# Routed experts on tokens sorted by expert group, in blocks of 512 rows, with a rebuilt gate stage

**Trace summary.** The page is one execution under the profiler, slowest core; times in us unless marked ns, Lnnn a source line. Parts: engine busy times, 40 slices in busy tenths (PEclk is TensorE's granted clock), DMA queues, the critical chain, the costliest instruction groups (busy, mean ns, idle before and its releaser), DMA issues. The chain is left out here.

```text
span 2147.8 us, 27737 instructions
## 1 busy us (share of the span) xinstructions
PE 1987.9 (93%) x8468; PEld 1485.4 (69%) x8468; DVE 1370.5 (64%) x2360; ACT 1168.5 (54%) x2208; POOL 1388.2 (65%) x1109
## 2 busy tenths in 40 slices
PE   5665899999999999999966999989999999999998
PEld 2332567777777777777645777768888878888886
DVE  5664888888888888888827556145555555555554
ACT  4664788888888888888825233223333333333331
POOL 2555888888888888888810333356766766677762
PEclk7776999999999999999987999999999999999999
DMA  5775423464346434443135221133233322333324
GB/s 186 249 282 202 170 81 118 155 210 151 118 157 216 153 118 157 146 145 117 49 98 198 96 78 50 39 124 97 94 97 98 98 98 84 98 98 98 98 93 156
DMA packets 102766, 277.45 MB, mean 129 GB/s; under 512 B 10720, under 2 KB 12896, under 8 KB 100624
## 3 DMA queue, kind: packets, MB, share of 16 engines
q1 hardware_dynamic: 102672, 276.34, 38.2%
HBM read 223.61 MB, written 52.69 MB: 129 GB/s over the span
## 5 line engine op out<-in xcount | busy, mean ns | idle before, releaser
L1737 POOL TENSOR_TENSOR h_s<-hf,h_s 128x512 fp32r<-128x512 f32 x256 | 331.6, 1296 | 204.3 <-ACT h_s L1708 204.3
L1056 POOL TENSOR_TENSOR y_s<-y_s,hb 128x512 f32<-128x512 f32 x256 | 331.0, 1293 | 147.5 <-DVE hb L1019 142.2
L1708 ACT CAST h_s<-hf 128x512 fp32r<-128x512 f32 x256 | 158.9, 621 | 466.3 <-DVE hf L1758 464.5
L1753 DVE SCALAR_TENSOR_TENSOR rc<-z,cwb 128x512 f32<-128x512 f32 x256 | 177.1, 692 | 328.7 <-PE z L40 328.6
L1046 POOL TENSOR_TENSOR hb<-dt_s,bcs 128x512 f32<-128x512 f32 x256 | 328.6, 1284 | 6.9 <-DMA bcs<-s_bc 6.9
L1014 DVE TENSOR_TENSOR_SCAN da<-da,hb 128x512 f32<-128x512 f32 x256 | 312.7, 1221 | 0.0
L890 PE MATMUL ops<-pt_s,v_s 128*128 128x512 f32 x512 | 264.4, 598 | 1.7 <-ACT pt_s L944 1.6
L1002 DVE TENSOR_REDUCE nmax<-sps 128x1 f32<-128x512 f32 x256 | 176.9, 691 | 125.0 <-PE sps L40 124.1
L932 ACT ACTIVATE p_s<-sps,nmax 128x512 f32<-128x512 f32 x256 | 176.3, 688 | 144.6 <-DVE nmax L1002 144.3
L880 PEld LDWEIGHTS tps<-ident,p_s 128*128 128x128 f32 x1024 | 127.7, 140 | 137.1 <-issue 135.6
L38 PE MATMUL z<-xl,w_s 128*128 128x512 f32 x512 | 200.1, 391 | 8.1 <-POOL w_s L1724 8.1
(11 more groups left out here) (257 smaller groups left out, 4231.1 us busy)
## 6 DMA issues: line engine op xcount, KB each, us to landing
w_n<-in_L_ffn_w SPq DMA_DIRECT2D x129, 256.0 KB, 3.8
bcs<-s_bc SPq DMA_DIRECT2D x64, 512.0 KB, 3.8
wo_s<-s_wo SPq DMA_DIRECT2D x64, 512.0 KB, 4.6
cwb<-s_cw SPq DMA_DIRECT2D x64, 512.0 KB, 3.8
wq_b<-s_wq SPq DMA_DIRECT2D x32, 512.0 KB, 4.2
wq_a<-s_wq SPq DMA_DIRECT2D x30, 512.0 KB, 3.2
s_wo<-halves SPq DMA_DIRECT2D x16, 512.0 KB, 3.0
s_wq<-halves SPq DMA_DIRECT2D x14, 512.0 KB, 3.2
```

The lines of the kernel that those rows point to most:

```text
L1056: pool.tensor_tensor(y, y, hb[:, m % HB], ALU.add).then_inc(m_add, 1)
L1737: pool.tensor_tensor(h_s[:, n, LO], hf[:, n], h_s[:, n, HI].bitcast(F32), ALU.subtract)\
L1753: dve.scalar_tensor_tensor(rc[:, n % 2], zps[n][:], 0.0, cwb[:, u.q, c * T:c * T + T], ALU.max, ALU.mult)\
```

**Old kernel.**

| | us |
|---|---|
| median of 3 runs | 2148.33 (2146.98 to 2150.22) |
| the profiled execution, its own time | 2149.53 |
| its span | 2147.8 |
| TensorE busy | 1987.9 (93%) |
| VectorE busy | 1370.5 (64%) |
| ScalarE busy | 1168.5 (54%) |
| GpSimd busy | 1388.2 (65%) |
| granted TensorE clock, mean | 0.959 |

**Task.**

```python
scores = sigmoid(x @ gate_w.T)                 # 2048 x 32
sb = scores + gate_bias
grp = sb.reshape(T, G, E // G)                 # G = 4 groups, E = 32
group_scores = top_k(grp, 2)[0].sum(-1)
_, gidx = top_k(group_scores, TOPK_G)          # 2 groups of 4
masked = where(group is chosen, grp, -inf)
_, topi = top_k(masked, TOP_K)                 # 8 experts of the 16 left
wsel = scores at topi, scaled to a sum of 2.5
cw = zeros((T, E)); cw[t, topi] = wsel
x_lat = x @ fc1_w.T                            # 512 -> 256
h = relu2(einsum('tl,eil->eti', x_lat, w1)) * cw.T[:, :, None]
y_lat = einsum('eti,eli->tl', h, w2)
routed = y_lat @ fc2_w.T                       # 256 -> 512
shared = relu2(x @ shared_up_w.T) @ shared_down_w.T
out = x_before + shared + routed
```

**Change tried.** The routed experts run on rows sorted by group. The gate stage computes latent and gate logits token by token (`rows`: 256 latents and 32 weights), counts each token's place within its two groups by small matmuls with a triangle of ones, and GpSimd scatters each row twice by indirect DMA into a DRAM table with a region of 2048 rows a group, zeroed during attention. A table names the 11 blocks of 512 rows that hold tokens; blocks that are not needed name a spare block. The expert stage loads a block, transposes latents and weights on TensorE, runs the 8 experts of the block's group, transposes the sum back and stores it as rows. The output stage gathers each token's two rows, adds, transposes and projects them. The sum with the shared expert stays in SBUF (`g.part`), and the host lays the gate-stage weights out, so their transposes go; GpSimd takes their low parts. Stages that were loops are written out.

```diff
@@ attention_and_scan, SyncE @@
+                z, rest = divmod(i - 24, 8)
+                if rest == 0 and 0 <= z < SETS:
+                    sp.dma_start(scr.rows[z * T:(z + 1) * T].rearrange("(p r) (h c) -> p (r h) c", p=P, h=2),
+                                 h.zero[:].unsqueeze(1).to_broadcast([P, 2 * T // P, ROW // 2])).then_inc(rows_st, 16)
+                    sp.dma_start(scr.yr[z * T:(z + 1) * T].rearrange("(p r) (h c) -> p (r h) c", p=P, h=2),
+                                 h.zero[:, 0:P].unsqueeze(1).to_broadcast([P, 2 * T // P, P])).then_inc(rows_st, 16)
...
-def gate_route_shared(nc, dm, g, gate_w, gate_bias, fc1_w, fc2_w, up_w, down_w, scr):
+def gate_and_shared(nc, dm, g, gate_bias, fg_w, fc2_w, up_w, down_w, scr):
...
+            def scatter(b):
+                pool.wait_ge(fx_ok, b * ST + ST)
+                pool.wait_ge(idx_ok, b + 1)
+                pool.wait_ge(cw_ok, b + 1)
+                for s in range(ST):
+                    for a in range(2):
+                        pool.indirect_dma_start(scr.rows, bass.IndirectOffsetOnAxis(g.at[:, a, b * ST + s:b * ST + s + 1], 0),
+                                                rows[:, b % 2, s], None).then_inc(row_st[b % 2], 16)
...
+            for n in range(ITEMS):
+                low(n)
+            for b in range(B):
+                if b:
+                    scatter(b - 1)
                 for j in range(SJ + 1):
                     if j < SJ:
+                        square(b, j)
                     if j:
+                        square_low(b, j - 1)
+            scatter(B - 1)
...
+            def latent(b, s):
...
+                split_matmuls(pe, fx[s % 2][:, 0:ROW], [(xt[:, HI, k, c], xt[:, LO, k, c]) for k in range(KT)],
+                              [(fg_t[:, HI, k], fg_t[:, LO, k]) for k in range(KT)]).then_inc(fx_ps, 1)
...
+            def places(b):
...
+                pe.matmul(fx[0][:, 0:ST * G], tri[:], flat, start=True, stop=False)
+                for d in range(1, ST):
+                    pe.matmul(fx[0][:, d * G:ST * G], ones[:], flat[:, 0:(ST - d) * G], start=False, stop=False)
+                pe.matmul(fx[0][:, 0:ST * G], ones[:], seen[:].rearrange("p s g -> p (s g)"), start=False, stop=True)\
+                    .then_inc(pl_ps, 1)
...
@@ routed_experts @@
-    HALVES = 2
-    TILES = TC * IT
-    ALL = HALVES * E
+    EG = dm.E // G
+    ALL = BLOCKS * EG
+    RAW = 3
+    CW, X0, X1, Y0_, Y1_ = 1, 2, 3, 4, 5
...
+            def load_rows(j):
+                if j >= 2:
+                    sp.wait_ge(t_ps, use(j - 2, 2) + 1)
+                sp.dma_start(xr[:, j % 2], scr.rows[bass.ds(at[j] * T, T)].rearrange("(s p) c -> p s c", p=P)).then_inc(xr_in[j % 2], 16)
...
+            def load_weights(X):
+                j, e = divmod(X, EG)
+                q = X % RAW
+                expert = group[j] * EG + e
+                if X >= RAW:
+                    sp.wait_ge(w1_lo, X - RAW + 1)
+                sp.dma_start(w1_n[:, q], w1[bass.ds(expert, 1)].rearrange("o p a i -> p (o a i)")).then_inc(w1_in[q], 16)
...
+            for X in range(ALL + 1):
+                j, e = divmod(X, EG)
+                for n in range(IT):
+                    if X < ALL:
+                        up(X, n)
+                    if X:
+                        down(X - 1, n)
+                if j + 1 < BLOCKS:
+                    if e == CW:
+                        cw_transpose(j + 1)
+                    if e in (X0, X1):
+                        x_transpose(j + 1, e - X0)
+                if 0 < j < BLOCKS and e in (Y0_, Y1_):
+                    y_transpose(j - 1, e - Y0_)
+            for half in range(2):
+                y_transpose(BLOCKS - 1, half)
...
@@ VectorE of routed_experts @@
+                    dve.scalar_tensor_tensor(rc[:, n], zps[n][:], 0.0, cwb[:, X % RAW], ALU.max, ALU.mult).then_inc(rc_ok, 1)
+                    if X:
+                        dve.wait_ge(hl_ok, t - IT + 1)
+                    dve.wait_ge(rc_ok, t + 1)
+                    dve.scalar_tensor_tensor(hf[:, n], zps[n][:], 0.0, rc[:, n], ALU.max, ALU.mult).then_inc(hf_ok, 1)
+                    if n == 0:
+                        w2_low(X)
...
@@ routed_output @@
+        @block.gpsimd
+        def _(pool):
+            for n in range(TILES):
+                for a in range(2):
+                    pool.indirect_dma_start(yg[:, n, a], None, scr.yr, bass.IndirectOffsetOnAxis(g.at[:, a, n:n + 1], 0))\
+                        .then_inc(y_in[n], 16)
...
@@ laid_out, on the host @@
+    v["gate_fc1"] = by_row(np.concatenate([v["L0_ffn_fc1_w"], v["L0_ffn_gate_w"]], axis=0).T)
+    for name in ("L0_ffn_fc2_w", "L0_ffn_shared_up_w", "L0_ffn_shared_down_w"):
+        v[name] = by_row(v[name].T)
```

More of the change, by code:

```diff
@@ L16 @@
 WQ_KEPT = 2
+G = 4
+RB = 4
+BLOCKS = 11
+ROW = 288
 SPLITS = (5, 14, 23, 32)
@@ L695, in attention_and_scan @@
     LEAD = 6
+    SETS = scr.rows.shape[0] // T
     DA, HB, OB, PB, NB = 2, 7, 7, 9, 4
@@ L1125, in gate_route_shared @@
[L1125 to L1152, removed]
@@ L1153, in gate_route_shared @@
-        xb_in = [ctx.enter_context(nc.semaphore(f"g_xb_in{q}")) for q in range(ST)]
-        part_st = [ctx.enter_context(nc.semaphore(f"g_part_st{q}")) for q in range(ST)]
-        block = ctx.enter_context(nc.Block())
[L1157 to L1161, removed]
+        names = ("fg_in f2_in up_in dn_in w_hi w_lo c_in x_in y_in z_ok var1 std1 sz_ok yt_ps g1 x2_ok var2 std2 xn_ok t_ps "
+                 "xt_hi xt_lo fx_ps fx_ok sc_ok sel_ok pl_ps seen_ok idx_ok cw_ok u_ps r_ok h_ok h_hi h_lo d_ps d_ok chain made "
+                 "tot_ps tab_ok").split()
@@ new lines, in gate_and_shared @@
+        (fg_in, f2_in, up_in, dn_in, w_hi, w_lo, c_in, x_in, y_in, z_ok, var1, std1, sz_ok, yt_ps, g1, x2_ok, var2, std2, xn_ok, t_ps,
+         xt_hi, xt_lo, fx_ps, fx_ok, sc_ok, sel_ok, pl_ps, seen_ok, idx_ok, cw_ok, u_ps, r_ok, h_ok, h_hi, h_lo, d_ps, d_ok, chain, made,
+         tot_ps, tab_ok) = sems = [nc.alloc_semaphore("g_" + n) for n in names]
+        row_st = [nc.alloc_semaphore(f"g_row_st{q}") for q in range(2)]
+        ctx.callback(free_semaphores, nc, sems + row_st)
+        block = ctx.enter_context(nc.Block())
@@ L1178, in _ @@
[L1178 to L1207, removed]
@@ new lines, in _ @@
+            sp.dma_start(g.part[:, 2:4].rearrange("p b s c -> p (b s) c"), down_w).then_inc(dn_in, 16)
+            sp.dma_start(f2_n[:], fc2_w).then_inc(f2_in, 16)
+            sp.wait_ge(x_in, 16)
+            load_x(1)
+            for b in range(1, B):
+                sp.wait_ge(yt_ps, b * ST)
+                sp.wait_ge(y_in, b * 16)
+                load_y(b)
+                if b + 1 < B:
+                    sp.wait_ge(w_lo, F2)
+                    sp.wait_ge(x_in, (b + 1) * 16)
+                    load_x(b + 1)
@@ L1212, in _, with low @@
+            for q in range(2):
+                sp.wait_ge(row_st[q], 16 * 2 * ST * (B // 2))
         @block.gpsimd
         def _(pool):
-            pool.sem_inc(h_lo, 4)
-            pool.memset(lower[:], 1.0).then_inc(low0, 1)
-            pool.wait_ge(low0, 1)
-            pool.affine_select(out=lower[:], in_=lower[:], compare_op=ALU.is_gt, fill=0.0, base=0,
-                               pattern=[[1, G], [-1, G]], channel_multiplier=0).then_inc(low1, 1)
-            with pool.Fori(0, B) as b:
+            def low(n):
+                loaded, raw, hi, lo = weight(n)
+                pool.wait_ge(w_hi, n + 1)
+                pool.tensor_tensor(lo, raw, hi.bitcast(F32), ALU.subtract).then_inc(w_lo, 1)
@@ L1252, in relu, with score_of, square_high @@
+            def score_of(b):
+                act.wait_ge(fx_ok, b * ST + ST)
+                if b:
+                    act.wait_ge(cw_ok, b)
+                act.activation(score[:], rows[:, b % 2, :, L:ROW], ACT.Sigmoid).then_inc(sc_ok, 1)
+            def relu(b, j):
+                act.wait_ge(u_ps, b * SJ + j + 1)
+                t = b * SJ + j
+                if t >= 4:
+                    act.wait_ge(h_lo, t - 3)
                 act.activation(hr[:, j % 4], up[j % 2][:], ACT.Relu).then_inc(r_ok, 1)
-            def high(g_, j):
+            def square_high(b, j):
@@ L1315, in _, with x_high @@
-            batches(act, first_body, body)
+            def x_high(b, k):
+                act.wait_ge(t_ps, b * KT + k + 1)
+                if b and k == 0:
+                    act.wait_ge(u_ps, b * SJ)
+                act.copy(xt[:, HI, k], tp[k % 2][:]).then_inc(xt_hi, 1)
+            for n in range(UP):
+                high(n)
+            root(var1, std1, 0)
+            for n in range(UP, UP + 4):
+                high(n)
+            for s in range(ST):
+                silu(0, s)
+            for n in range(UP + 4, UP + 10):
+                high(n)
@@ new lines, in _ @@
+            root(var2, std2, 0)
+            for n in range(UP + 10, F2):
+                high(n)
+            for k in range(KT):
+                x_high(0, k)
```

(272 more changed lines are left out.)

754 lines of the change are left out of this document (321 added, 433 removed).

**Predicted.** TensorE was taken to bound the routed experts. From 2148 us: experts 179 less, gate stage 20 less, sorted-load setup 8 more, output stage 18 more, zero-filling 3 more, giving 1978 us, range 1930 to 2035.

**Effect.** New time over old: 0.9348, so faster.

The changed kernel takes 2008.09 us (median of 4 runs, 2006.42 to 2009.95), the kernel before 2147.72 us (now also over 4 runs): a ratio of 0.9348, with a 95% interval of 0.9332 to 0.9364, 139.6 us less. The profiled execution took 2009.46 us, its span is 2007.6 us.

The account below looks back on a forecast made before the run.

Parts of the forecast that it names:

- The main cause: Routed experts: 176 slots instead of 256 at TensorE's 2.73 us each, so 481 us instead of 699 before transposes.
- The slot: Routed experts: TensorE stays the bound at 2.73 us a slot, since GpSimd's and VectorE's work fits within 5.46 us a pair.
- about 2 us of slack a slot: Routed experts: spare time claimed for GpSimd and VectorE beside TensorE, an expert pair lasting 5.46 us.
- strongest way to the other side: Routed experts: relu-split chain no longer hides, slots take 4 us, scatters and gathers cost double: 2185 us; slower given 0.04.
- The transposes: Routed experts: 20 more a block, 220 at 0.15 us each cost 33 us, plus 6 us for bubbles.
- a start only 3.7 us longer where 8 had been allowed: Start of the routed experts: setting up the sorted loads costs 8 us.
- The gate stage: Gate stage: smaller projections, and no weight transposes or VectorE weight subtractions in the first batch, together save 20 us.
- the longer router and the scatters hide behind the shared expert: Gate stage: the added router work and GpSimd's scatters cost no time.
- The output stage: Last expert to the end, 39.5 us before: 32 GpSimd gathers, start and last store make it 18 us longer.
- 1.3 us a gather: Output stage: each of 32 gathers priced like a 128x512 GpSimd operation, 42 us in all.
- Zero-filling 19 MB: During attention: zero-filling costs perhaps 3 us.

**Why the prediction was right, and where its sum was not.**

**The main cause, right.** The forecast was 1978 us (1930 to 2035), 170 us less, and 139.6 us came. It rested on the number of expert slots, 176 instead of 256, at TensorE's pace of 2.73 us a slot (one tile of 128 hidden rows over 512 tokens). That is the cause of the gain: with five spare blocks added, so that the changed kernel runs 256 slots like the kernel before, it took 2240.9 us, 94.8 us more than the kernel before. The five blocks cost 45.9 us each. So the 80 slots that the sorting saves are worth some 230 us with their transposes, and everything else in the change costs some 90.

**The slot, right.** TensorE was to stay the bound with two tiles an expert instead of four. It was busy 44.00 of 44 us in a stretch of the experts, and two successive tiles on VectorE start 2.72 us apart where no transpose lies between, as before. The forecast allowed "about 2 us of slack a slot"; by its own prices that is 2.0 us on VectorE and 1.6 on GpSimd for a pair of slots, and even so the slack was enough. Its strongest way to the other side, a slot of 4 us because the chain of relu and split no longer hides, did not come about: in that stretch TensorE never waited for a tile, nor for the loads, at 164 GB/s instead of 94. (The 2185 us given for that way does not follow from its terms: 704 us of slots in place of 481 alone makes 1978 into 2201.)

**The transposes, priced too high.** Twenty transposes a block, at 0.15 us each and with an allowance for short gaps, were to cost 39 us in all. The first relu-square of the experts starts at 1447.38 us and the last at 1946.49; less 175 steps of 2.72 us, 23 us are left for all transposes and hand-overs. With that, and a start only 3.7 us longer where 8 had been allowed (11.8 us instead of 8.1, from TensorE's last shared product to its first expert product), the experts fell by 188 us, not 171. The 0.15 us was the time of a group divided by its number in attention; in a row and at full clock the transposes here start 0.09 to 0.1 us apart.

**The gate stage, the step that failed.** The prediction took 20 us off it: the projections would need less of TensorE, the weight transposes and subtractions would go from the first batch, and "the longer router and the scatters hide behind the shared expert". It grew by 24 us, 44 us off, more than the whole miss of 30. The stage was priced as TensorE's work. TensorE's busy time in a later batch hardly changed (58.1 us before, 58.7 after, part of the latter at half clock); what grew was its idle time, from 1.7 to 6.7 us. For beside it runs a chain through VectorE and ScalarE (normalise, gate, transpose, normalise, transpose) that TensorE's other work had covered. What opened the gaps:

- The router now goes on until the token places are counted, and VectorE freed the bank of the last down product only after that: 1.94 us idle and about 1.7 us of half clock. With that addition moved ahead of the places a batch fell from 65.5 to 61.9 us and the kernel to 1999.2 us.
- The kernel before had the gate logits ahead of the shared up projection and the latents behind it, work for both gaps of the chain. The change made one block of 6.4 us of them, ahead of it, and the second gap opened, 3.5 us a batch. The same block delays the chain itself: its copies stand in ScalarE's queue ahead of the next square root, for which VectorE now waits 3.4 us instead of 0.3. With the block put behind the up projection that delay was gone, but TensorE's gap had moved: the kernel took 2003.0 us, 5 us less, with overlapping intervals. With the block cut in two, one half ahead and one behind, and with the earlier addition, a batch took 59.4 us and the kernel 1987.5 us. So the loss came from where this work stands, not from its amount, nor from the scatters, which were there in the run that recovered it. How much of it is TensorE's order and how much ScalarE's is open, since these runs moved both together.
- The first batch was to gain some 12 us (20 less 2 in each of four batches) and lost 3.2: 98.7 us from the last attention sum to the first router, 95.5 before. TensorE's work was not its bound even in the kernel before, where TensorE was busy 21 us of the stage's first 47, so the weight transposes had little to give back. The weight subtractions left VectorE, but on GpSimd they slow it: four gating products took 6.10 us beside them and 2.50 without. With GpSimd started later those products took 2.50 us and the kernel 2007.8 us, as without that edit, since the same subtractions then held up the next batch's normalisation for 7.3 us.

The two edits that move the addition and cut the block give back 20.6 us. They bring the gate stage to 290.0 us, about the 287.2 of the kernel before and not the 267 of the forecast. The rest of the loss is in the last batch: 82.0 us from the router of the third batch to the last sum of the shared expert, 72.1 before, and still 78.1 with both edits. Its trace has waits for GpSimd's split (4.2 us) and for an addition behind the block table (3.4 us); that they are the cause was not tried.

**The output stage, right.** Forecast 18 us longer, it grew by 21.6. The guess of 1.3 us a gather, taken from another GpSimd operation, held (1.25 us from start to start): the 32 gathers took 39.8 us of the 42 given. The start and the last store took 21.3 us where 15.5 were allowed, 11.7 of them from the last relu-square to the first gather. Zero-filling 19 MB was to cost 3 us of attention. The last attention sum came 2.1 us later, and over the traces of the changed kernel and its variants 1.3 to 3.6 us, against the one trace of the kernel before.

The miss of 30 us is thus 44 in the gate stage and 4 in the output stage, less 17 in the experts and 1 in attention. That it was no larger is partly luck: the transposes and the start of the experts, priced too high, made up for part of the gate stage.

**What to carry to other kernels.**

Sorting rows so that each expert group meets only its own tokens pays by the slots it removes, where one engine is busy without a gap; count them and price a slot by that engine's step. Before work is taken from the busy engine or moved on it, ask which chain on the other engines it was covering, and what it will stand in front of in their queues: work moved there can open a wait, and may be worth more cut in two, one half in each gap. When work goes to an idle engine, look at what runs beside it: GpSimd's free time was not free for VectorE.

**What the runs showed of the hardware.**

VectorE slows beside GpSimd, and in an unexpected measure: a 128x4 product that takes 0.16 us with GpSimd idle took 7.29 us, and ended 0.03 us after GpSimd's unbroken row of 128x512 subtractions. The Trainium skill, in "SBUF — State Buffer", section "Who interferes with whom", says that a VectorE instruction with two SBUF inputs contends with a GpSimd instruction that reads SBUF, through a port pair that one of them holds for its whole instruction while the other blocks. The trace agrees that the product blocks. But it stayed blocked over about six GpSimd instructions of 1.25 us, not for the rest of one; here the measurement decides. The kernel before slowed in the same way: the last step of its second normalisation, four 128x512 operations, took 5.06 us in a later batch, beside GpSimd's work, and 1.92 us in the first, with GpSimd idle.

A gap of 1.94 us behind a few very small matmuls was followed by some 3.4 us at half clock. An indirect DMA of 128 rows holds GpSimd 0.95 us and the next follows after 0.30.
